# Convolutional linear attention on one core: sums over 257 adjoining columns, the chunk turned by two transfers, and re-ordered work at the start, at the first batch's end and in the tail

## The chip, the cores and the metric

The kernel runs on one core of a Trainium2 chip. TensorE (PE) does the matrix products; VectorE (DVE), ScalarE (ACT) and GpSimd (POOL) work on the results; SyncE (SP) issues nearly all transfers. The metric is the device time of one execution in microseconds, given as the median of several runs.

## The reference

For 16 images of 256 channels and 64 x 64 positions (N = 4096), fp32. `_gn` is a group norm over 32 groups of 8 channels, and the result is added to x:

```python
qkv = jnp.einsum('oc,bcn->bon', w_qkv, xf)
qkv = qkv.reshape(B, C, 3, N).transpose(0, 3, 1, 2)
q = jax.nn.relu(qkv[..., 0]); k = jax.nn.relu(qkv[..., 1]); v = qkv[..., 2]
v = jnp.concatenate([v, jnp.ones((B, N, 1), dtype=v.dtype)], axis=-1)
kv = jnp.einsum('bnc,bnv->bcv', k, v)
out = jnp.einsum('bnc,bcv->bnv', q, kv)
out = out[..., :-1] / (out[..., -1:] + EPS)
y = jnp.einsum('oc,bcn->bon', w_proj, out.transpose(0, 2, 1))
scale = bn_gamma / jnp.sqrt(bn_var + BN_EPS)
y = (y - bn_mean[:, None]) * scale[:, None] + bn_beta[:, None]
```

## The kernel before

The positions of all images are cut into 128 chunks (`NC`) of 512 columns, 8 to a batch (one image); a chunk has two units of 256 columns, so there are 256 units. Every fp16 operand is carried as a high and a low part, and each product is three matmuls: high by high, high by low, low by high.

Per unit PE does 12 matmuls of 256 columns for the keys (`keys`, L784 to L786), 12 for the sums k^T [x, 1] (`sums`, L803 to L805), 12 for the queries (`queries`, L823 to L825), and 6 of 512 columns for half the output rows of a chunk (`outputs`, L840 to L842). The sums take x turned, `xt`, where each of the two channel halves lies in a block of 128 columns with a column of ones behind it: L803 and L805 stream 258 columns in two pieces of 129, L804 256 in two pieces of 128. Once per batch the sums become the next weights: `sums_out` (DVE L673 to L682, ACT L459) and `queries_weights` (ACT L465, POOL L374 and L379) fill `bx`, one transposing transfer (`turn_between`, L309) turns it to `by`, and queries of the batch and `product` (L855 to L857) read that.

The program is written engine by engine, each with its own order, over slots s (one chunk) and halves i. Queries run `QLAG` = 10 slots behind the keys and outputs `OLAG` = 12 behind, so ten slots of queries and outputs alone stand at the end (the tail). PSUM has 8 banks: 0 and 1 hold the sums, 2 and 3 (4 and 5 too at first) the keys, 4 and 5 the queries, 6 and 7 the outputs; bank 7 also the product.

A query unit goes PE L823 to L825; ACT `q_relu` (L439, with the row sum, the denominator); DVE `denominators` (L649, L652); ACT `q_hi` (L448); DVE `q_lo` (L658). Only then is its bank free. SP turns the chunk (`turn_q`, L297) and PE takes it up in `outputs`; DVE `finish` (L668) adds it to x, to which ACT has added a bias (`add_bias`, L433, two chunks in each slot of `bias_at`), and SP stores it. At the end of DVE's order `q_lo` of unit 255 stands ahead of `finish` of outputs 248 to 255.

On SP a half issues, in this order, a store, `turn_q`, `turn_between`, `turn_x` (L289, x of the next chunk, one transfer of 16 blocks of 128 columns) and a load (L269). The program starts with the weights of the keys, 8 chunks of x, channel statistics on DVE (`channel_stats`, L592) as they land, the group statistics, and a first split of x into high and low in four halves of a chunk on ACT (L414) and DVE (`split_first`, L703); from then on POOL makes the low part (L359, L365).

Of the kernel before, what the change touches and what calls it, by code (L numbers as in the profile page):

```python
# [6 lines left out]
F16 = mybir.dt.float16  # L7
# [4 lines left out]
P = 128  # L12
# [4 lines left out]
TINY = 1e-30  # L17


def attention_program(nc, x, w_qkv, w_proj, gamma, beta, bn_mean, bn_var, out):  # L20
# [7 lines left out]
    P1 = P + 1  # L28
    TP = P + 16
# [44 lines left out]
    CASTS = 2 * (EARLY - 1)  # L74

# [9 lines left out]
    HALVES = half + 1  # L85

# [6 lines left out]
    with ctx:  # L93
# [20 lines left out]
        wide = late[:, 14 * C:14 * C + P]  # L114

        den = sb("den", [P, 2, 2])
        lifted = sb("lifted", [P, 2, 2])
        rden = sb("rden", [P, 2, 2])
# [49 lines left out]
        def ps_sum(h):  # L168
            return ps[:, h, 0:H * P1].rearrange("p (g c) -> p g c", g=H)
# [3 lines left out]

        def ps_q(unit):
            return ps[:, 4 + unit % 2, :].rearrange("p (n c) -> p n c", n=2)


        def turned(g):
            return qt[:, g % 2] if g < NC - NCH else xsp[:, g % SR]
# [43 lines left out]
        s_wqf = sem("s_wqf")  # L223
        s_rks = sem("s_rks")
# [24 lines left out]
        def split_count(g, i=1):  # L249
            return 2 * g + 1 + i if g < 2 else g + 3  # L250

        def half_of(i):
            return slice(i * CH // 2, (i + 1) * CH // 2)


        def weights_behind(b):
            return NCH * (b + 1) + (2 if b == 0 else 1)
# [4 lines left out]
        def _(sp):  # L262
# [20 lines left out]
            def turn_x(g):  # L283
# [41 lines left out]
            for half in range(HALVES):  # L325
# [18 lines left out]
            sp.wait_ge(s_last, 16 * H)  # L344

        @block.gpsimd
        def _(pool):
# [3 lines left out]
                                    base=0, pattern=[[-1, P]], channel_multiplier=1).then_inc(s_id, 1)  # L351
            def normalise(g, at=slice(0, CH)):
# [3 lines left out]
                if b and g - 1 == weights_behind(b - 1):  # L356
# [5 lines left out]
            def split_lo(g, i=1, at=slice(0, CH)):  # L362
                pool.wait_ge(s_xn, H * split_count(g, i))
                pool.wait_ge(s_xhi, split_count(g, i))
                nc.gpsimd.tensor_tensor(xsp[:, g % SR, 1, :, at], xn[:, :, at], xsp[:, g % SR, 0, :, at],  # L365
                                        ALU.subtract).then_inc(s_xlo, 1)

            def queries_weights(b):
# [7 lines left out]
                for h in range(H):  # L376
                    pool.wait_ge(s_wqf, H * b + h + 1)
# [4 lines left out]
            normalise(1, half_of(1))  # L382
            split_lo(1, 1, half_of(1))
# [8 lines left out]
        def _(act):  # L392
            A = nc.scalar
            for n, v in enumerate((gamma, beta, bn_mean, bn_var)):
                act.dma_start(bn[:, n, :], v.rearrange("(h p) -> p h", p=P),
                              allow_slow_non_contiguous=True).then_inc(s_w, 16)
            act.wait_ge(s_wt, 1)
            A.copy(wkh[:, :, :], ps_two(4)).then_inc(s_wthi, 1)
            act.wait_ge(s_bnv, 1)
            A.activation(bs[:, 1, :], bs[:, 0, :], ACT.Sqrt).then_inc(s_bnsqrt, 1)  # L400
            act.wait_ge(s_wt, 2)
# [521 lines left out]
```

## Time and profile before

| | us |
|---|---|
| median of 3 runs (1408.99 to 1411.83) | 1409.86 |
| the profiled execution's own time | 1411.05 |
| its span | 1409.2 |
| PE busy | 1375.4 (98%) |
| DVE busy | 975.0 (69%) |
| ACT busy | 887.3 (63%) |
| POOL busy | 511.2 (36%) |

A profile is one execution. Its span runs from the first instruction to the last; the execution's own time has 1.85 us more around it. A row of the timeline gives start, duration, engine, line, operation and shapes, and in brackets how long the engine was idle before it and what ended that. A matmul's listed duration includes the time to drain, so one that follows at once starts before the listed end of the one ahead; the time a matmul costs is the distance of two starts.

### The profile page before, as it was taken

To read this page: it belongs to the slowest core of one execution; us is meant where nothing else is said; L and a number is where in the kernel's file an instruction comes from. 1 tells how busy PE (TensorE), PEld (TensorE's weight loads), DVE (VectorE), ACT (ScalarE), POOL (GpSimd) and SP (SyncE) were. 2 spreads that over 40 slices of the span, in tenths; PEclk is the share of its full clock that TensorE was granted. 3 is DMA by queue.
4 is the path that set the end of the run, shared out by engine and by line. 5 is a ranking of instruction groups with operands and counts; after the bars stand their busy time and mean duration, and the time that the engine had idled before them with its cause. 6 is when DMAs were issued, how large, how long until landed. Compare 5 with 4: busy or idle time off the path is not lost.

```text
span 1409.2 us, 29655 instructions
## 1 busy us (share of the span) xinstructions
PE 1375.4 (98%) x10965; PEld 1071.9 (76%) x10965; DVE 975.0 (69%) x2239; ACT 887.3 (63%) x2298; POOL 511.2 (36%) x451
## 2 busy tenths in 40 slices
PE   4999999999999999999999999999999999999988
PEld 3877777777777777777777777777777777777754
DVE  7957767676676767767677676767767677664566
ACT  3557675757666565665666656576666666667574
POOL 2743434334343342533333343342433334343100
PEclk9999999999999999999999999999999999999999
DMA  8778988989899998999989899899998989776687
GB/s 279 152 167 180 218 201 199 214 181 232 196 207 211 193 213 194 213 206 195 213 189 226 196 203 203 201 214 200 205 208 194 220 190 219 185 170 150 131 177 197
DMA packets 637728, 279.82 MB, mean 199 GB/s; under 512 B 571024, under 2 KB 572048, under 8 KB 637584
## 3 DMA queue, kind: packets, MB, share of 16 engines
q1 hardware_dynamic: 636496, 277.92, 89.1%
q8 instruction: 87, 1.43, 0.4%
q14 instruction: 57, 0.47, 0.1%
q10 hardware_dynamic: 1088, 0.00, 0.0%
HBM read 68.16 MB, written 67.11 MB: 96 GB/s over the span
## 4 chain that ended last, share of the span: by engine, by line
PE 86%; ACT 1%; DVE 1%; DMA 0%; issue 0%; ACTq 0%; DVEq 0%
PE ps L823 7%; PE ps L824 7%; PE ps L825 7%; PE ps L840 7%; PE ps L842 7%; PE ps L841 7%; PE ps L803 7%; PE ps L805 7%; PE ps L804 7%; PE ps L784 7%; PE ps L785 7%; PE ps L786 7%; PE ps L855 0%; PE ps L857 0%; PE ps L856 0%; ACT ps L439 0%
## 5 line engine op out<-in xcount | busy, mean ns | idle before, releaser
L365 POOL TENSOR_TENSOR xsp<-xn,xsp 128x1024 f16<-128x1024 f32 (+1 forms) x127 | 269.1, 2119 | 662.0 <-ACT xsp L421 623.1
L448 ACT ACTIVATE late<-ps,rden 128x256 f16<-128x256 f32 x512 | 214.5, 470 | 281.3 <-DVE rden L652 280.3
L644 DVE SCALAR_TENSOR_TENSOR klo<-ps,khi 128x512 f16<-128x512 f32 x256 | 176.9, 691 | 210.5 <-ACT khi L427 210.3
L823 PE MATMUL ps<-by,xsp 128*128 128x256 f16 x1024 | 278.8, 272 | 5.8 <-DVE late L658 3.5
L803 PE MATMUL ps<-xt,khi 128*128 128x258 f16 x1024 | 279.5, 273 | 2.4 <-DVE klo L644 1.4
L784 PE MATMUL ps<-wkh,xsp 128*128 128x256 f16 x1024 | 280.2, 274 | 1.4 <-DVE xsp L703 1.4
L805 PE MATMUL ps<-xt,klo 128*128 128x258 f16 x1024 | 280.6, 274 | 0.0
L785 PE MATMUL ps<-wkl,xsp 128*128 128x256 f16 x1024 | 280.3, 274 | 0.0
L786 PE MATMUL ps<-wkh,xsp 128*128 128x256 f16 x1024 | 280.1, 274 | 0.0
L825 PE MATMUL ps<-by,xsp 128*128 128x256 f16 x1024 | 279.3, 273 | 0.0
L824 PE MATMUL ps<-by,xsp 128*128 128x256 f16 x1024 | 279.1, 273 | 0.0
L804 PE MATMUL ps<-xt,khi 128*128 128x256 f16 x1024 | 278.5, 272 | 0.0
L439 ACT ACTIVATE ps<-ps 128x256 f32<-128x256 f32 x512 | 192.0, 375 | 105.5 <-PE ps L825 104.5
L359 POOL TENSOR_SCALAR xn<-xs,gneg,grstd 128x512 f32<-128x512 f32 (+1 forms) x254 | 192.1, 765 | 148.1 <-DVEq L638 101.5
L658 DVE SCALAR_TENSOR_TENSOR late<-ps,rden,late 128x256 f16<-128x256 f32 x512 | 222.1, 475 | 7.6 <-ACT late L448 7.6
L649 DVE TENSOR_SCALAR lifted<-den,deps 128x2 f32<-128x2 f32 x256 | 105.1, 411 | 135.7 <-ACT ps L439 131.8
L668 DVE SCALAR_TENSOR_TENSOR xs<-ps,oscale,xs 128x512 f32<-128x512 f32 x256 | 191.6, 749 | 4.0 <-PE ps L842 3.7
L840 PE MATMUL ps<-late,mt 128*128 128x512 f16 x480 | 181.9, 379 | 0.0
L841 PE MATMUL ps<-late,mt 128*128 128x512 f16 x480 | 181.9, 379 | 0.0
L842 PE MATMUL ps<-late,mt 128*128 128x512 f16 x480 | 181.9, 379 | 0.0
L427 ACT ACTIVATE khi<-ps 128x512 f16<-128x512 f32 x256 | 152.8, 597 | 46.1 <-PE ps L786 45.5
L433 ACT ACTIVATE xs<-xs,obias 128x512 f32<-128x512 f32 x256 | 166.3, 720 | 0.0
(112 smaller groups left out, 1846.4 us busy)
## 6 DMA issues: line engine op xcount, KB each, us to landing
xs<-in_x SPq DMA_DIRECT2D x128, 512.0 KB, 4.5
out<-xs SPq DMA_DIRECT2D x127, 512.0 KB, 3.2
xt<-xsp SPq DMA_TRANSPOSE x128, 4.7
late<-late SPq DMA_TRANSPOSE x120, 4.5
late<-in_L_conv_w_qkv SPq DMA_DIRECT2D x3, 256.0 KB, 9.7
out<-xs SPq DMA_DIRECT2D x2, 256.0 KB, 3.0
late<-in_L_conv_w_proj SPq DMA_DIRECT2D x1, 256.0 KB, 10.7
by<-bx SPq DMA_TRANSPOSE x16, 4.7
```

What stands on the lines that cost most here:

```text
L784: T.matmul(k_out, x_hi[:, h, at], wkh[:, h, :], start=(h == 0), stop=False)
L785: T.matmul(k_out, x_hi[:, h, at], wkl[:, h, :], start=False, stop=False)
L786: last = T.matmul(k_out, x_lo[:, h, at], wkh[:, h, :], start=False, stop=(h == H - 1))
L803: T.matmul(ps_sum(h), kh, ones, start=(first and n == 0), stop=False)
L804: T.matmul(ps_sum(h)[:, :, 0:P], kh, lo, start=False, stop=False)
L805: last = T.matmul(ps_sum(h), kl, ones, start=False, stop=(final and n == 1))
L823: T.matmul(q_out, x_hi[:, h, at], wq[:, 0, h, :], start=(h == 0), stop=False)
L824: T.matmul(q_out, x_hi[:, h, at], wq[:, 1, h, :], start=False, stop=False)
L825: last = T.matmul(q_out, x_lo[:, h, at], wq[:, 0, h, :], start=False, stop=(h == H - 1))
L840: T.matmul(ps[:, 6 + i, :], mt[:, b % 2, h, 0, at], q_high, start=(h == 0), stop=False)
L841: T.matmul(ps[:, 6 + i, :], mt[:, b % 2, h, 0, at], q_low, start=False, stop=False)
L842: last = T.matmul(ps[:, 6 + i, :], mt[:, b % 2, h, 1, at], q_high, start=False, stop=(h == H - 1))
```

## The change

The sums: `xt` now has both channel halves side by side, 256 columns and the ones, so L803 and L805 stream 257 adjoining columns and L804 256. For that `xsp` is laid out with the channel half outside high and low, and `turn_x` issues two transfers of 8 blocks for each chunk.

The start: DVE loses the low part of the key weights (POOL makes it) and the variance of the batch norm, the negated mean follows the variance that ACT waits for, and a Newton step has three operations for four; chunk 0 is split in steps of 128, 128 and 256 columns; the four small vectors are loaded when chunk 4 of x has landed; the square root of the batch norm moves behind the first split.

The first batch's end: the low part of the first query weights is made on DVE, by way of bank 6, not on POOL, and the loads of chunks 16 to 21 are issued in slots 2 to 7, with none in slots 8 and 9.

The tail: query units from 236 on use four banks (2 to 5), ACT does `q_relu` of a unit ahead of `q_hi` of the one before, DVE `finish` ahead of the denominators; the last product goes to bank 0; the last output is made in two halves of 256 columns, each finished and stored alone. `bias_at` gives one chunk per slot, two in two of eight slots, and now runs to slot 137.

```diff
--- before
+++ after
-    P1 = P + 1
-    TP = P + 16
+    C1 = C + 1
+    TC = C + 16
...
-    for slot in range(BIASES, NC + 4):
+    for slot in range(BIASES, NC + OLAG):
         due = sum(len(chunks) for chunks in bias_at.values())
         if slot % NCH not in (0, NCH - 1):
-            bias_at[slot] = range(due, min(due + 2, slot - 1, NC))
+            bias_at[slot] = range(due, min(due + (2 if slot % NCH in (1, 4) else 1), NC))
...
+    load_at = {2 * (g - FIRST): (g,) for g in range(FIRST, FIRST + NCH)}
+    load_at.update({2 * (g - NCH - 4): (g,) for g in range(FIRST + NCH, XR)})
+    load_at.update({2 * (g - LEAD): (g,) for g in range(XR, NC)})
...
+    QR = 4
+    SPREAD = 2 * (NC - QLAG)
...
-        xsp = sb("xsp", [P, SR, 2, H, CH], F16)
+        xsp = sb("xsp", [P, SR, H, 2, CH], F16)
-        xt = sb("xt", [P, 2, 2, H, CB, TP], F16)
+        xt = sb("xt", [P, 2, 2, CB, TC], F16)
...
         def ps_sum(h):
-            return ps[:, h, 0:H * P1].rearrange("p (g c) -> p g c", g=H)
+            return ps[:, h, 0:C1]
...
         def ps_q(unit):
-            return ps[:, 4 + unit % 2, :].rearrange("p (n c) -> p n c", n=2)
+            bank = 4 + unit % 2 if unit < SPREAD or unit % QR < 2 else unit % QR
+            return ps[:, bank, :].rearrange("p (n c) -> p n c", n=2)
+        def ps_m(b):
+            return ps_two(7 if b < B - 1 else 0)
+        def ps_last(n):
+            return ps[:, 7 - 7 * n, 0:CH // 2]
...
+        steps = [(0, 0, P), (0, P, CH // 2), (0, CH // 2, CH), (1, 0, CH // 2), (1, CH // 2, CH)]
...
         def weights_behind(b):
-            return NCH * (b + 1) + (2 if b == 0 else 1)
+            return NCH * (b + 1) + 1
...
                 if g == NC - 1:
-                    for h in range(H):
-                        sp.wait_ge(s_out, H * g + h + 1)
-                        sp.dma_start(od[b, :, h, bass.ds(j * CH, CH)], xs[:, g % XR, h]).then_inc(s_last, 16)
+                    sp.wait_ge(s_out, H * g + 1)
+                    sp.dma_start(od[b, :, 0, bass.ds(j * CH, CH)], xs[:, g % XR, 0]).then_inc(s_last, 16)
+                    for n in range(2):
+                        sp.wait_ge(s_out, H * g + 2 + n)
+                        sp.dma_start(od[b, :, 1, bass.ds(j * CH + n * CH // 2, CH // 2)],
+                                     xs[:, g % XR, 1, n * CH // 2:(n + 1) * CH // 2]).then_inc(s_last, 16)
...
-                sp.dma_start_transpose(xt[:, g % 2].rearrange("p l h n c -> p (l h n) c")[:, :, 0:P],
-                                       xsp[:, g % SR].rearrange("p l h c -> p (l h c)")
-                                       ).then_inc(s_xt[g % 2], 16)
+                for h in range(H):
+                    sp.dma_start_transpose(xt[:, g % 2].rearrange("p l n c -> p (l n) c")[:, :, h * P:(h + 1) * P],
+                                           xsp[:, g % SR, h].rearrange("p l n -> p (l n)")).then_inc(s_xt[g % 2], 16)
...
-                if i == 0 and FIRST + s < EARLY:
-                    load(FIRST + s)
-                if i == 0 and EARLY <= s + LEAD < NC:
-                    load(s + LEAD)
+                for g in load_at.get(half, ()):
+                    load(g)
...
+            nc.gpsimd.tensor_tensor(wkl[:, :, :], wk32[:, :, :], wkh[:, :, :], ALU.subtract).then_inc(s_wtlo, 1)
...
-                if g >= NCH and g == weights_behind(g // NCH - 1):
+                if g >= 2 * NCH and g == weights_behind(g // NCH - 1):
                     queries_weights(g // NCH - 1)
...
+            act.wait_ge(s_wt, 1)
+            A.copy(wkh[:, :, :], ps_two(4)).then_inc(s_wthi, 1)
+            A.copy(wk32[:, :, :], ps_two(4)).then_inc(s_wk32, 1)
+            act.wait_ge(s_load[NCH // 2], 16)
             for n, v in enumerate((gamma, beta, bn_mean, bn_var)):
...
-            act.wait_ge(s_bnv, 1)
-            A.activation(bs[:, 1, :], bs[:, 0, :], ACT.Sqrt).then_inc(s_bnsqrt, 1)
...
                     uq = 2 * (s - QLAG) + i
+                    if u > 2 * NC and uq < 2 * NC:
+                        q_relu(uq)
                     if 0 <= uq - 1 < 2 * NC:
                         q_hi(uq - 1)
...
-                    if 0 <= uq < 2 * NC:
+                    if 0 <= uq < 2 * NC and u <= 2 * NC:
                         q_relu(uq)
...
-            def keys_weights():
-                dve.wait_ge(s_wthi, 1)
-                V.tensor_tensor(wkl[:, :, :], ps_two(4), wkh[:, :, :], ALU.subtract).then_inc(s_wtlo, 1)
...
-                    step(V.tensor_scalar(gneg[:, b % 2, :], gback[:, 0, 0:2 * H:2], -1.0, None, ALU.mult))
                     V.scalar_tensor_tensor(gvar[:, :], gback[:, 0, 1:2 * H:2], GN_EPS, gback[:, 1, 0:2 * H:2],
                                            ALU.add, ALU.add).then_inc(s_gvar, 1)
+                    step(V.tensor_scalar(gneg[:, b % 2, :], gback[:, 0, 0:2 * H:2], -1.0, None, ALU.mult))
...
+                if u == 2 * NC - 1:
+                    for n in range(2):
+                        at = slice(n * CH // 2, (n + 1) * CH // 2)
+                        dve.wait_ge(s_o, u + 1 + n)
+                        V.scalar_tensor_tensor(xs[:, g % XR, h, at], ps_last(n), oscale[:, h:h + 1],
+                                               xs[:, g % XR, h, at], ALU.mult, ALU.add).then_inc(s_out, 1)
+                    return
...
+                if b == 0:
+                    dve.wait_ge(s_ksr, 1)
+                    for h in range(H):
+                        V.tensor_scalar(ps_two(6)[:, h, :], wnq[:, h, :], ksr[:, h:h + 1], None, ALU.mult
+                                        ).then_inc(s_wq32, 1)
...
+                if b == 0:
+                    for h in range(H):
+                        dve.wait_ge(s_wq32, h + 1)
+                        dve.wait_ge(s_wqhi, h + 1)
+                        V.scalar_tensor_tensor(bx[:, 1, 1, :, h, :], ps_two(6)[:, h, :].rearrange(
+                            "p (i c) -> p i c", i=H), 1.0, bx[:, 1, 0, :, h, :], ALU.mult, ALU.subtract
+                            ).then_inc(s_wqlo, 1)
...
+                    if 0 <= uo < 2 * NC and u > 2 * NC:
+                        finish(uo)
-                    if 0 <= uq < 2 * NC:
+                    if 0 <= uq < 2 * NC and u <= 2 * NC + 1:
                         denominators(uq)
-                    if 0 <= uo < 2 * NC:
+                    if uq + 1 < 2 * NC and u > 2 * NC:
+                        denominators(uq + 1)
+                    if 0 <= uo < 2 * NC and u <= 2 * NC:
                         finish(uo)
...
-                    pe.wait_ge(s_xt[g % 2], 16 * (g // 2 + 1))
+                    pe.wait_ge(s_xt[g % 2], 16 * H * (g // 2 + 1))
...
-                    ones = xt[:, g % 2, 0, :, 2 * i + n, 0:P1]
-                    lo = xt[:, g % 2, 1, :, 2 * i + n, 0:P]
+                    ones = xt[:, g % 2, 0, 2 * i + n, 0:C1]
+                    lo = xt[:, g % 2, 1, 2 * i + n, 0:C]
...
-                if u >= 2:
+                if u < 2:
+                    pe.wait_ge(s_klo, WIDE - 1 + u)
+                elif u < SPREAD + 2:
                     pe.wait_ge(s_qlo, u - 1)
+                elif u < SPREAD + QR:
+                    pe.wait_ge(s_klo, 2 * NC)
                 else:
-                    pe.wait_ge(s_klo, WIDE - 1 + u)
+                    pe.wait_ge(s_qlo, u - QR + 1)
...
-    step(V.tensor_tensor(t1, r, r, ALU.mult))
-    step(V.tensor_tensor(t2, t1, v, ALU.mult))
-    step(V.tensor_scalar(t1, t2, -0.5, 1.5, ALU.mult, ALU.add))
-    step(V.tensor_tensor(res, r, t1, ALU.mult))
+    step(V.scalar_tensor_tensor(t1, r, -0.5, v, ALU.mult, ALU.mult))
+    step(V.tensor_tensor(t2, t1, r, ALU.mult))
+    step(V.scalar_tensor_tensor(res, t2, 1.5, r, ALU.add, ALU.mult))
```

On DVE, behind the sums of the first batch (`ksum`, `ksr`, `rks` are small vectors, `bx` the weights to be turned), before:

```order
L644 SCALAR_TENSOR_TENSOR klo<-ps,khi 128x512 x2
L673 TENSOR_SCALAR ksum<-ps 128x2
L676 SCALAR_TENSOR_TENSOR ksr<-ps,rho 128x2
L679 RECIPROCAL rks<-ksum 128x2
L682 SCALAR_TENSOR_TENSOR bx<-ps,rks,bx 128x2x128 x2
L592 BN_STATS bst<-xs 128x6 x2
```

and now:

```order
L674 SCALAR_TENSOR_TENSOR klo<-ps,khi 128x512 x2
L710 TENSOR_SCALAR ksum<-ps 128x2
L713 SCALAR_TENSOR_TENSOR ksr<-ps,rho 128x2
L716 RECIPROCAL rks<-ksum 128x2
L720 TENSOR_SCALAR ps<-wnq,ksr 128x256 x2
L724 SCALAR_TENSOR_TENSOR bx<-ps,rks,bx 128x2x128 x2
L730 SCALAR_TENSOR_TENSOR bx<-ps,bx 128x2x128 x2
L622 BN_STATS bst<-xs 128x6 x2
```

Four instructions (L720, L730) have come to DVE, in place of POOL's four of L374 and L379.

On SP around that batch's transfer (`by<-bx`), before:

```order
L269 DMA xs<-in_x 128x2x512
L289 DMA_TRANSPOSE xt<-xsp 128x16x128
L269 DMA xs<-in_x 128x2x512
L309 DMA_TRANSPOSE by<-bx 128x16x128
L289 DMA_TRANSPOSE xt<-xsp 128x16x128
L269 DMA xs<-in_x 128x2x512
```

and now:

```order
L294 DMA xs<-in_x 128x2x512
L318 DMA_TRANSPOSE xt<-xsp 128x8x128 x2
L337 DMA_TRANSPOSE by<-bx 128x16x128
L318 DMA_TRANSPOSE xt<-xsp 128x8x128 x4
L294 DMA xs<-in_x 128x2x512
```

The load ahead of `by<-bx` is gone, and each turn of x has become two.

On ACT, the last instructions (`ps,den<-ps` is `q_relu`, `late<-ps,rden` is `q_hi`, `xs<-xs,obias` is `add_bias`), before:

```order
L439 ACTIVATE ps,den<-ps 128x256 x2
L448 ACTIVATE late<-ps,rden 128x2x128 x2
L439 ACTIVATE ps,den<-ps 128x256 x2
L448 ACTIVATE late<-ps,rden 128x2x128 x2
L93 UNCONDITIONAL_BRANCH
```

and now:

```order
L470 ACTIVATE ps,den<-ps 128x256 x2
L479 ACTIVATE late<-ps,rden 128x2x128 x2
L464 ACTIVATE xs<-xs,obias 128x512 x4
L479 ACTIVATE late<-ps,rden 128x2x128 x2
L101 UNCONDITIONAL_BRANCH
```

The bias of chunks 126 and 127 now stands between the last two `q_hi`; before, the last bias was that of chunk 127 in slot 130.

## Rows read from the trace of the kernel before

**Rows 1.** By stretch: busy PE, PEld, DVE, ACT, POOL (instructions); PEclk, DMA share, GB/s.

```profile
80.00:100.00 20.00, 17.77 (x148) 14.97 (x146) 9.16 (x18) 10.49 (x28) 5.26 (x6) 0.91 0.68 149
...
400.00:600.00 200.00, 200.00 (x1610) 156.70 (x1609) 141.08 (x320) 128.01 (x335) 78.43 (x69) 1.00 0.95 207
```

**Rows 2.** Timeline of PE, one half slot: the first matmul of each kind.

```profile
405.60 0.27 PE L784 MATMUL ps<-wkh,xsp 128*128 128x256 f16 x1
...
406.91 0.27 PE L803 MATMUL ps<-xt,khi 128*128 128x258 f16 x1
...
408.24 0.27 PE L823 MATMUL ps<-by,xsp 128*128 128x256 f16 x1
...
409.54 0.38 PE L840 MATMUL ps<-late,mt 128*128 128x512 f16 x1
...
410.84 0.27 PE L784 MATMUL ps<-wkh,xsp 128*128 128x256 f16 x1
```

**Rows 3.** Timeline of the start.

```profile
18.76 0.58 ACT L402 COPY late<-ps 128x512 f32<-128x512 f32 x1 [5.74 <-PE ps L768]
...
24.57 0.37 PE L784 MATMUL ps<-wkh,xsp 128*128 128x256 f16 x1 [1.39 <-DVE xsp L703]
...
25.95 5.91 SPq L289 DMA_TRANSPOSE xt<-xsp  x2
...
30.74 0.28 PE L803 MATMUL ps<-xt,khi 128*128 128x258 f16 x1
```

**Rows 4.** Timeline of the tail.

```profile
1338.62 0.27 PE L823 MATMUL ps<-by,xsp 128*128 128x256 f16 x1
...
1348.29 2.55 ACT L433 ACTIVATE xs<-xs,obias 128x512 f32<-128x512 f32 x4
...
1391.61 0.27 PE L823 MATMUL ps<-by,xsp 128*128 128x256 f16 x1
...
1393.12 0.37 ACT L439 ACTIVATE ps<-ps 128x256 f32<-128x256 f32 x1 [0.40 <-PE ps L825]
...
1394.48 0.84 ACT L448 ACTIVATE late<-ps,rden 128x256 f16<-128x256 f32 x2 [0.50 <-DVE rden L652]
...
1397.03 0.38 PE L840 MATMUL ps<-xsp,mt 128*128 128x512 f16 x1 [1.35 <-DVE xs L668]
...
1405.00 0.75 DVE L668 SCALAR_TENSOR_TENSOR xs<-ps,oscale,xs 128x512 f32<-128x512 f32 x1 [0.54 <-PE ps L842]
```

**Rows 5.** Timeline behind the first batch's sums (SPq is SP's queue).

```profile
72.79 0.17 DVE L679 RECIPROCAL rks<-ksum 128x2 f32<-128x2 f32 x1
...
73.56 0.88 DVE L682 SCALAR_TENSOR_TENSOR bx<-ps,rks,bx 128x256 f16<-128x256 f32 x2 [0.60 <-ACT bx L459]
...
73.78 0.90 ACT L465 ACTIVATE bx<-wnq,ksr 128x256 f16<-128x256 f32 x2
...
75.23 1.30 POOL L379 TENSOR_TENSOR bx<-xn,bx 128x256 f16<-128x256 f32 x2
...
76.60 3.63 SPq L309 DMA_TRANSPOSE by<-bx  x1
...
82.47 0.28 PE L823 MATMUL ps<-by,xsp 128*128 128x256 f16 x1 [2.23 <-DMA by<-bx]
...
83.75 0.42 PE L825 MATMUL ps<-by,xsp 128*128 128x256 f16 x1
...
86.94 0.32 PE L786 MATMUL ps<-wkh,xsp 128*128 128x256 f16 x1
```

**Rows 6.** Waits of PE, 20 to 1338 us (in total, times, longest).

```profile
PE ps L803 <- DVE klo L644: 1.4, 2, 1.0
...
PE ps L803 <- DVE bx L682: 1.0, 1, 1.0
```

**Rows 7.** Waits of SP's queue (in total, times, longest).

```profile
SPq L281 <- DVE xs L668: 252.4, 108, 5.4
SPq L297 <- DVE late L658: 245.2, 128, 6.4
```

More of the change, by code:

```diff
@@ L50, in attention_program @@
     bias_at = {}
-    for slot in range(BIASES, NC + 4):
+    for slot in range(BIASES, NC + OLAG):
         due = sum(len(chunks) for chunks in bias_at.values())
         if slot % NCH not in (0, NCH - 1):
-            bias_at[slot] = range(due, min(due + 2, slot - 1, NC))
+            bias_at[slot] = range(due, min(due + (2 if slot % NCH in (1, 4) else 1), NC))
+        assert sum(len(chunks) for chunks in bias_at.values()) >= min(slot - OLAG + 2, NC)
     assert sum(len(chunks) for chunks in bias_at.values()) == NC
@@ L74, in attention_program @@
     CASTS = 2 * (EARLY - 1)
+    load_at = {2 * (g - FIRST): (g,) for g in range(FIRST, FIRST + NCH)}
+    load_at.update({2 * (g - NCH - 4): (g,) for g in range(FIRST + NCH, XR)})
+    load_at.update({2 * (g - LEAD): (g,) for g in range(XR, NC)})
+    assert sum(len(chunks) for chunks in load_at.values()) == NC - FIRST
     LAST_SUMS = 2 * (NC + QLAG - NCH)
@@ L223, in attention_program @@
         s_wqf = sem("s_wqf")
+        s_wq32 = sem("s_wq32")
+        s_wk32 = sem("s_wk32")
         s_rks = sem("s_rks")
@@ L245, in attention_program, with split_count @@
         SMALL_LOADS = 4
[L249 to L253, printed above, removed]
+        steps = [(0, 0, P), (0, P, CH // 2), (0, CH // 2, CH), (1, 0, CH // 2), (1, CH // 2, CH)]
+        def split_count(g, i=1, n=1):
+            if g < 2:
+                return 1 + [step[0::2] for step in steps].index((g, (2 * i + n + 1) * P if g == i == 0 else (i + 1) * CH // 2))
+            return g + 1 + len(steps) - 2
         def weights_behind(b):
-            return NCH * (b + 1) + (2 if b == 0 else 1)
+            return NCH * (b + 1) + 1
         block = ctx.enter_context(nc.Block())
@@ L413, in split_hi @@
                 for h in range(H):
-                    last = A.activation(xsp[:, g % SR, 0, h, at], xs[:, g % XR, h, at], ACT.Identity,
+                    last = A.activation(xsp[:, g % SR, h, 0, at], xs[:, g % XR, h, at], ACT.Identity,
                                         bias=gshift[:, b % 2, h:h + 1], scale=grstd[:, b % 2, h:h + 1])
@@ L469, in product_hi @@
                 act.wait_ge(s_m, b + 1)
-                A.activation(mt[:, b % 2, :, 0, :], ps_two(7), ACT.Copy, scale=1.0 / (SPLIT * SPLIT)
+                A.activation(mt[:, b % 2, :, 0, :], ps_m(b), ACT.Copy, scale=1.0 / (SPLIT * SPLIT)
                              ).then_inc(s_mhi, 1)
             group_std(0)
-            for g in range(2):
-                for i in range(2):
-                    split_hi(g, i, half_of(i))
+            for g, first, end in steps:
+                split_hi(g, slice(first, end))
             for s in range(NC + OLAG):
@@ L695, in split_first @@
             def split_first(n):
-                g, i = divmod(n, 2)
-                at = half_of(i)
+                g, first, end = steps[n]
+                at = slice(first, end)
                 for h in range(H):
@@ L709, in _ @@
                 channel_stats(g)
-                if g == 1:
-                    keys_weights()
-                if g == 3:
-                    batch_variance()
             for stage in group_stats(0):
                 stage()
-            for n in range(3):
+            for n in range(len(steps) - 1):
                 split_first(n)
@@ L772, in keys @@
                 g, i = divmod(u, 2)
-                if i == 0 or g < 2:
-                    pe.wait_ge(s_xlo, split_count(g, i))
+                if (i == 0 or g == 1) and u > 0:
+                    pe.wait_ge(s_xlo, split_count(g, i if g < 2 else 1))
                 if u >= WIDE:
@@ L803, in sums @@
                         T.matmul(ps_sum(h), kh, ones, start=(first and n == 0), stop=False)
-                        T.matmul(ps_sum(h)[:, :, 0:P], kh, lo, start=False, stop=False)
+                        T.matmul(ps_sum(h)[:, 0:C], kh, lo, start=False, stop=False)
                         last = T.matmul(ps_sum(h), kl, ones, start=False, stop=(final and n == 1))
@@ L837, in outputs @@
                 at = slice(i * P, (i + 1) * P)
+                if u == 2 * NC - 1:
+                    for n in range(2):
+                        for h in range(H):
+                            q_high, q_low = [turned(g)[:, l, h, n * CH // 2:(n + 1) * CH // 2] for l in range(2)]
+                            T.matmul(ps_last(n), mt[:, b % 2, h, 0, at], q_high, start=(h == 0), stop=False)
+                            T.matmul(ps_last(n), mt[:, b % 2, h, 0, at], q_low, start=False, stop=False)
+                            last = T.matmul(ps_last(n), mt[:, b % 2, h, 1, at], q_high, start=False,
+                                            stop=(h == H - 1))
+                        last.then_inc(s_o, 1)
+                    return
                 for h in range(H):
@@ L848, in product @@
                     pe.wait_ge(s_pvlo, 1)
-                else:
+                elif b < B - 1:
                     pe.wait_ge(s_out, 2 * (NCH * (b + 1) + 2 - OLAG))
```

74 lines of the change are left out of this document (42 added, 32 removed).

## The prediction

> **What bounds the kernel now.** I read the busy time by stretch first, then PE's timeline of one half slot, then PE's waits in order of time, and at each wait the timelines of the engines behind it. In the middle PE is busy for all of 200 us, at the full of its two clock levels (2.4 GHz, granted 1.00), with the DMA engines at a share of 0.95 [rows 1]. A half slot is 12 matmuls for the keys (1.31 us), 12 for the sums (1.33), 12 for the queries (1.30) and 6 for the outputs (1.30): 5.24 us [rows 2]. 256 of them are 1341.4 us; 16 products of 12 matmuls at 1.31 / 12 each add 21.0. The first key matmul starts at 24.57 [rows 3] and the last output has been added up to 1405.00, with 4.2 us of finishing and storing behind it [rows 4]. So 1405.00 - 24.57 - 1362.4 = 18.0 us in which PE waited or ran at its lower clock level (1.2 GHz). The change can win a piece of these 18 us, of the two ends, and of the sums' 1.33; nothing else is on the path.
>
> **The change, part by part** (against the profiled execution, 1411.05 us).
>
> *Start: -0.5 us.* PE's first key matmul came 1.39 us after PE had run dry, but the next thing, the first sums at 30.74, follows the transfer that turns chunk 0, issued at 25.95: 4.79 us [rows 3]. That transfer, not the first key, sets when PE goes on, since keys that start earlier end up waiting for it. Its issue needs all of chunk 0 split. Off DVE's chain ahead of it go two small operations (0.17 us each by their like, L679 [rows 5], 0.2 with the hand-over), so -0.4; the 0.7 us of key weights may count or not, for x lands chunk by chunk meanwhile. The split takes three steps instead of two (+0.25, an estimate), and the switch of ACT's function now stands behind the copy that ends at 18.76 + 0.58 [rows 3]. The chunk then takes two transfers. Bounds of the second: nothing, since the bytes are the same, to 4.79 if it began when the first had landed. Two whole turns were issued in 5.91 us, hence overlapped [rows 3]; I take 0.3. From -1.1 (loads sooner, small vectors out of the way) + 0.3 + 0.25 I get -0.5; ends -1.5 and +1.0, or +4 with a serial second transfer.
>
> The Trainium skill, DMA: Bandwidth & Descriptors, Rules for kernel authors, says that two transfers to disjoint partition halves only serialize and that one should be used (here the halves are of the columns), and its section on the anatomy of one DMA puts a fixed cost of about 2.0 us on each, measured for transfers issued from GpSimd. With that figure, an estimate, in place of my 0.3 the sum would come out 1.7 us higher; the row with two turns in 5.91 us speaks for less.
>
> *First batch's end: -2.0 and -1.6 us.* Queries of batch 0 waited 2.23 us for `by` (82.47), which was issued at 76.60, when POOL's four instructions had ended at 75.23 + 1.30 [rows 5]. Now DVE goes on from 72.79 + 0.17 with two products into PSUM, two `bx` as before and two subtractions. The new four have no row; nearest are DVE's own `bx`, 0.88 for two, of like size. Three pairs end at 75.60, and ACT's part (73.78 + 0.90) is in time. That is 0.9 sooner. The transfer took 5.8 us from its issue, which alone lasted 3.63 behind a load; that load is moved away, and a turn without one took 4.79 [rows 3]. 75.65 + 4.79 = 80.4, where PE runs dry at 80.24. So 2.0 of the 2.23 us go (ends -0.9, if it still takes 5.8, and -2.2). What is queued behind on DVE, statistics and two key units, moves back by 1.8 us; PE has the other key banks until then.
>
> After that wait PE ran 1.3 us at the full level, then at the lower one: from 83.75 to 86.94 a matmul of 256 columns is listed with 0.42 instead of 0.27 us [rows 5], and the granted clock of that stretch is 0.91 [rows 1]. 3.2 us at half speed are 1.6 us lost. An idle time of 1.35 us (at 1397.03) has no such sequel [rows 4], so without the wait I take all of it (ends 0 and -1.6).
>
> *From 100 to 160 us: -1.4 us.* PE waits 1.4 us for the low part of the keys and 1.0 for `bx` of the second batch [rows 6]; behind these are full orders on ACT and DVE, where ACT has four bias instructions (2.55 us [rows 4]) in nearly every slot of that stretch. Halving that and taking one Newton step out should free more than half; ends 0 and -2.4. Later batches show no wait of this kind, so nothing is won there.
>
> *Sums: -2.0 us.* A unit of sums takes 0.02 to 0.03 us more than one of keys or queries, though it streams only 16 columns more, 16 x 1.31 / 3072 = 0.007 us [rows 2]. One end: only the columns count, 8 fewer per unit, 0.0034 x 256 = -0.9. The other: all of 0.025 but 8 columns is due to the two pieces, 0.0216 x 256 = -5.5. I take -2.0, nearer to the first, because 257 is as odd a length as 129 was.
>
> The Trainium skill, TensorE: Matmul & The Clock Gate, Back-to-back issue gap, has columns over 2.4 plus 2.5 ns and no term for pieces. By it the sums would win 0.9 us and the whole 1.1 less; the row of 1.33 is longer than it allows.
>
> *Tail: 0.0 us.* From the first query of the tail to the last PE takes 52.99 us [rows 4] for 19 x 1.31 + 16 x 1.30 + 1.31 = 47.0 of work (three of the 19 half slots have no outputs): 6.0 of waits, mostly for a query bank. Four banks and the early `q_relu` take the latency out, but ACT gets more to do here: 10 chunks of bias instead of 3, at 2.55 / 2 = 1.28 us. A unit costs ACT 0.86 (1393.12 to 1394.48 less the 0.50 waited) and 0.84, 1.70 in all [rows 4]. 19 units, 8 of the biases, and 2.4 for `bx` and the product (a pair is 0.90 [rows 5]) are 44.9 us, against PE's 47.0: it fits on the mean, but not behind the double biases of slots 129 and 132. Followed unit by unit, query 248 waits 1.6 us, 244 and 252 0.3 each; the last query starts 3.8 sooner.
>
> Then the last pair of biases (slot 137) stands between `q_hi` of 254 and of 255. Before, `q_hi` of 255 began 2.87 us after the last query's start, and output 250 followed it by 2.55 (1397.03), since DVE has `q_lo` of 255 ahead of `finish` of 248, for which output 250 waits. Now it is 1.51 to `q_relu`, 0.8 for it, 0.75 for `q_hi` of 254, 2.5 for the biases: 5.5. That gives back 2.6 of the 3.8. PE stands idle for some 4.1 us ahead of output 250, more than the 2.23 after which its clock fell, so I add the same 1.6. The last output in halves saves half of DVE's 0.75, 0.4. Together -3.8 + 2.6 + 1.6 - 0.4 = 0.0; ends -4.6 (the bias costs nothing there) and +1.5.
>
> At nothing go: POOL's low part of the key weights (POOL idle until the first split), the bias elsewhere (ACT is busy 128 of 200 us [rows 1]), the two transfers per chunk in the middle. There SP waits 252.4 + 245.2 us for its work [rows 7], 3.9 per chunk, which covers a second issue of at most 2.95 (5.91 / 2). If that cover is gone, `turn_q` and the outputs are late next.
>
> Sum: -0.5 - 2.0 - 1.6 - 1.4 - 2.0 + 0.0 = -7.5, hence 1403.55 for the profiled execution. The median of the runs shown, 1409.86, lies 1.19 below it, so the forecast is **1402.4 us**.
>
> **The rivals.** 0.2% or 2.8 us is about what can be told from no change, so the borders are 1407.0 and 1412.7.
>
> *The tail is won too.* If ACT keeps ahead, so that the last biases cost nothing, 4.2 us more go: 1398.2. For it: ACT's 44.9 against 47.0. Against: the place of the last pair in ACT's order. 0.17.
>
> *The first batch's wait stays.* If `by` lands no sooner (DVE late, or the two turns before it still in the queue), 2.0 and 1.6 come back: 1406.0. For it: SP's issue of 3.63 us shows a full queue. Against: the missing load. 0.13.
>
> *Slower: the turns by halves fill the DMA engines.* They are at 0.95 in the middle, which leaves 0.52 us per slot of 10.48. A turn moves 512 KB, 2.5 us at the 207 GB/s of that stretch [rows 1]. From 0.6 of a whole for each half (+0.5 per chunk) the transfers set the pace; at 0.65 it is 0.24 x 128 = 31 us, 1433. That is also how the skill's rule above, on serializing halves, would work in this kernel. For it: the share. Against: the same bytes in the same 128-column blocks, and shares that include waiting. 0.07.
>
> *Nothing adds up.* The new layout brings small waits in the first 150 us that eat the gain: 1409. 0.05.
>
> **How the numbers follow.** The forecast has 0.58. Faster by over 0.2% (below 1407.0): forecast 0.55 of that, 0.17, and 0.12 of the first batch's case, 0.84. Within 0.2%: 0.09. Slower by over 0.2%: 0.07. The range takes in the bounds of the sums and of the tail on the low side and the first batch's case on the high side: 1397.0 to 1406.8.
>
> **What would show it.** Right: L803's successor starts 0.109 to 0.110 us after it; the wait ahead of the first queries is below 0.5 us and no 0.42 us matmuls follow; a PE wait of about 4 us stands behind the last query, ended by DVE's `finish`, with ACT's biases ahead of the last `q_hi`, and slower matmuls after it. Wrong: PE waits on DMA in the middle, or a DMA share of 1.0 there; or no idle time ahead of output 250, which would be the tail won.

## The result, and the profile after

The changed kernel takes **1403.7 us** (median of 5 runs, 1401.85 to 1404.91), the kernel before 1409.86 beside it: a ratio of 0.9947, 95% interval 0.9936 to 0.9958 (the quotient of the two medians alone is 0.9956, near the upper end of the interval). That is faster by more than 0.2%, 1.3 us above the forecast and inside the range. The profiled execution took 1404.91 us, its span 1403.1, against 1411.05 and 1409.2: 6.1 us less, as in the medians.

Busy time by stretch, columns as in [rows 1]:

```profile
20.00:40.00 20.00, 17.18 (x109) 13.08 (x108) 16.94 (x45) 12.17 (x23) 11.17 (x11) 0.91 0.76 191
80.00:100.00 20.00, 19.89 (x182) 17.55 (x181) 10.30 (x22) 12.13 (x33) 5.86 (x6) 1.00 0.85 149
400.00:600.00 200.00, 200.00 (x1609) 157.20 (x1608) 140.34 (x320) 129.19 (x338) 78.43 (x69) 1.00 0.96 206
1380.00:1400.00 20.00, 16.39 (x84) 8.04 (x81) 11.48 (x25) 7.05 (x20) 0.00 (x0) 0.91 0.74 199
```

From 80 to 100 us PE is busy for 19.89 us at a granted 1.00, where it had 17.77 at 0.91. In exchange 20 to 40 us now shows 0.91. The middle is what it was: PE never idle, DMA share 0.96.

The start, timeline of PE and SP's queue:

```profile
23.68 0.37 PE L837 MATMUL ps<-wkh,xsp 128*128 128x256 f16 x1 [0.47 <-DVE xsp L752]
...
26.16 2.73 SPq L318 DMA_TRANSPOSE xt<-xsp  x2
...
31.31 0.28 PE L856 MATMUL ps<-xt,khi 128*128 128x257 f16 x1 [2.13 <-DMA xt<-xsp]
...
32.35 0.42 PE L856 MATMUL ps<-xt,khi 128*128 128x257 f16 x1
...
35.72 0.27 PE L837 MATMUL ps<-wkh,xsp 128*128 128x256 f16 x1
```

The first key comes 0.89 us sooner than in [rows 3], the first sums 0.57 later: the turn of chunk 0 was issued 0.21 later and landed after 5.15 us instead of 4.79. So PE waits 2.13 us, and from 32.35 to 35.72 its matmuls are listed with 0.42 us, half pace (the lower of its two levels, 1.2 of 2.4 GHz), which loses 3.37 / 2 = 1.7 us.

In the kernel before, PE had no such wait: its keys, the first 21 matmuls of them at half pace (24.57 to 28.79), lasted until the turn had landed. A row of its timeline, and its stretch from 20 to 40 us:

```profile
28.58 0.42 PE L785 MATMUL ps<-wkl,xsp 128*128 128x256 f16 x1
```

```profile
20.00:40.00 20.00, 18.61 (x129) 14.69 (x128) 17.88 (x42) 12.52 (x22) 11.51 (x12) 1.00 0.87 225
```

The granted clock reads 1.00 there and does not show these slow first keys, so the listed durations have to be read beside it.

Behind the first batch's sums, the rows that answer to [rows 5]:

```profile
74.72 0.86 DVE L720 TENSOR_SCALAR ps<-wnq,ksr 128x256 f32<-128x256 f32 x2
...
76.27 0.79 DVE L730 SCALAR_TENSOR_TENSOR bx<-ps,bx 128x256 f16<-128x256 f32 x2
...
77.19 3.18 SPq L337 DMA_TRANSPOSE by<-bx  x1
...
82.40 0.28 PE L880 MATMUL ps<-by,xsp 128*128 128x256 f16 x1
```

The three pairs on DVE take 2.3 us from 74.72 on (2.6 forecast), and the first queries at 82.40 show no wait and no half pace. The tail, which answers to [rows 4]:

```profile
1333.37 0.27 PE L880 MATMUL ps<-by,xsp 128*128 128x256 f16 x1
...
1385.34 2.55 ACT L464 ACTIVATE xs<-xs,obias 128x512 f32<-128x512 f32 x4
...
1387.79 0.83 ACT L479 ACTIVATE late<-ps,rden 128x256 f16<-128x256 f32 x2
...
1389.44 1.40 DVE L705 SCALAR_TENSOR_TENSOR xs<-ps,oscale,xs 128x512 f32<-128x512 f32 x2
...
1390.33 0.38 PE L907 MATMUL ps<-xsp,mt 128*128 128x512 f16 x1 [3.07 <-DVE xs L705]
...
1391.19 0.63 PE L907 MATMUL ps<-xsp,mt 128*128 128x512 f16 x1
...
1391.41 7.37 SPq L309 DMA_DIRECT2D out<-xs  x3
...
1399.45 1.04 DVE L702 SCALAR_TENSOR_TENSOR xs<-ps,oscale,xs 128x256 f32<-128x256 f32 x2
```

The last pair of biases stands ahead of the last `q_hi` (1387.79), DVE's `q_lo` and `finish` follow, and output 250 waits 3.07 us; matmuls of 512 columns then are listed with 0.63 instead of 0.38 us. The last result is there at 1400.49 (L702), 2.6 us before the span's end, and the stores of the three chunks ahead are issued by 1398.78.

### The profile page after: what moved, and what is told of

Same layout as the page of the kernel before. It is cut to its first block, busy times and chain, and to the rows that moved or that the text cites. A ratio compares the mean times of both kernels' runs of the same rounds, so it can differ in the third digit from the quotient of the medians.

```text
span 1403.1 us, 29801 instructions
## 1 busy us (share of the span) xinstructions
PE 1373.4 (98%) x10971; PEld 1076.5 (77%) x10971; DVE 967.9 (69%) x2229; ACT 887.1 (63%) x2301; POOL 509.2 (36%) x448
## 4 chain that ended last, share of the span: by engine, by line
PE 86%; ACT 2%; DMA 1%; DVE 0%; issue 0%; ACTq 0%; DVEq 0%
PE ps L907 7%; PE ps L909 7%; PE ps L908 7%; PE ps L880 7%; PE ps L882 7%; PE ps L881 7%; PE ps L856 7%; PE ps L857 7%; PE ps L858 7%; PE ps L837 7%; PE ps L839 7%; PE ps L838 7%; DMA xsp<-late 1%; ACT xs L464 1%; ACT late L479 1%; ACT ps L470 0%
## 5 line engine op out<-in xcount | busy, mean ns | idle before, releaser
L856 PE MATMUL ps<-xt,khi 128*128 128x257 f16 x1024 | 279.7, 273 | 3.4 <-DMA xt<-xsp 2.1
L858 PE MATMUL ps<-xt,klo 128*128 128x257 f16 x1024 | 279.8, 273 | 0.0
L679 DVE TENSOR_SCALAR lifted<-den,deps 128x2 f32<-128x2 f32 x256 | 101.6, 397 | 134.7 <-ACT ps L470 130.1
```

Of the source, the lines that this page charges most:

```text
L856: T.matmul(ps_sum(h), kh, ones, start=(first and n == 0), stop=False)
L858: last = T.matmul(ps_sum(h), kl, ones, start=False, stop=(final and n == 1))
```

## The experiments

Each kernel was timed beside the kernel before, whose median moved between 1409.9 and 1411.0 us, so ratios to it are compared; the changed kernel's is 0.9947.

**The layout alone** (kernel before, `xsp`, `xt` and `ps_sum` as changed):

```diff
-            return ps[:, h, 0:H * P1].rearrange("p (g c) -> p g c", g=H)
+            return ps[:, h, 0:C1]
...
+                for h in range(H):
+                    sp.dma_start_transpose(xt[:, g % 2].rearrange("p l n c -> p (l n) c")[:, :, h * P:(h + 1) * P],
+                                           xsp[:, g % SR, h].rearrange("p l n -> p (l n)")).then_inc(s_xt[g % 2], 16)
```

> The kernel before with the new layout alone: sums of 257 columns in one piece, chunks of x turned by two transfers; start, loads, biases and tail as before. Theory (the sums' gain is their pieces and stands by itself): a unit of sums goes from 1.328 to 1.317 us, 256 x 0.011 = -2.9; the first turn lands some 0.4 us later, +0.4; in all -2.5, about 1407.4 us. Rival 1 (the second transfer costs a wait at the start long enough for the lower clock, as in the changed kernel): -2.9 + 2.3 = -0.6, about 1409.3. Rival 2 (the second transfer delays the turns at the batches' ends): above 1409.9, with PE waits ended by DMA after 100 us.

**Two transfers alone** (kernel before, its old layout):

```diff
+                for l in range(2):
+                    sp.dma_start_transpose(xt[:, g % 2, l].rearrange("p h n c -> p (h n) c")[:, :, 0:P],
+                                           xsp[:, g % SR, l].rearrange("p h c -> p (h c)")
+                                           ).then_inc(s_xt[g % 2], 16)
```

> The kernel before with one edit: each chunk of x is turned by two transfers (high parts, low parts) in its old layout. It prices the second transfer by itself. Theory: the first sums come 0.4 us later (issue to landing 5.15 instead of 4.79) and nothing else changes: +0.4, 1410.3 us. Rival 1 (two transfers make PE wait over 2 us at the start and lower its clock): +2, 1411.9. Rival 2 (it costs in the middle too, where the DMA engines are at 0.95): +3 or more, with PE waits ended by the turned x.

Measured: the layout 1408.01 us, ratio 0.9981 (0.9972 to 0.9990); the two transfers 1409.8 us, 0.9993 (0.9985 to 1.0002). Two waits of PE that both kernels share with the one before, the first sums of the second batch and a query of the tail, span the middle. In the timeline of the kernel before:

```profile
151.37 0.28 PE L803 MATMUL ps<-xt,khi 128*128 128x258 f16 x1 [0.96 <-DVE bx L682]
...
1344.68 0.28 PE L823 MATMUL ps<-by,xsp 128*128 128x256 f16 x1 [0.69 <-DVE late L658]
```

With the layout alone:

```profile
82.53 0.28 PE L825 MATMUL ps<-by,xsp 128*128 128x256 f16 x1 [2.11 <-DMA by<-bx]
...
151.63 0.28 PE L805 MATMUL ps<-xt,khi 128*128 128x257 f16 x1 [0.99 <-DVE bx L684]
...
1342.72 0.28 PE L825 MATMUL ps<-by,xsp 128*128 128x256 f16 x1 [0.70 <-DVE late L660]
```

With two transfers alone:

```profile
82.54 0.28 PE L824 MATMUL ps<-by,xsp 128*128 128x256 f16 x1 [1.70 <-DMA by<-bx]
...
149.99 0.28 PE L804 MATMUL ps<-xt,khi 128*128 128x258 f16 x1 [0.96 <-DVE bx L683]
...
1343.31 0.28 PE L824 MATMUL ps<-by,xsp 128*128 128x256 f16 x1 [0.69 <-DVE late L659]
```

The distances are 1193.31, 1191.09 and 1193.32 us. The piece is worth 2.22 us over this stretch, the second transfer 0.01: it is hidden in the middle, as the prediction had it. 1193 of the 1341 us of half slots make 2.22 into some 2.5 for all sums. In PE's timeline from 400 to 520 us a unit of sums takes 1.317 us in one piece and 1.328 in two. By their ratios the two kernels come out 0.2 and 1.4 us better than expected, the first within its interval, the second just outside (its +0.4 us would be a ratio of 1.0003); behind the 1.70 us of the second no half pace followed (granted 1.00 from 80 to 100 us), behind the 2.11 of the first it did (0.91).

**Start, first remedy:** work put into PE's wait.

```diff
-            half = unit + 2
+            half = max(unit + 2, 3)
```

> The changed kernel with one edit: the first two units of sums both stand in half slot 3, so that PE has the keys of chunk 1's second half ahead of them while chunk 0 is being turned. Theory (the start loses 2.13 us of waiting and, by that wait, 1.7 us of half pace): PE waits about 1.0 us (for POOL's split, which ended at 30.2) and then has no half pace: -1.1 - 1.7 = -2.8, about 1400.9 us. Rival 1 (the half pace is the start's own and comes whatever the wait): -1.1, 1402.6. Rival 2 (the wait moves to the keys of chunk 2): about 0, 1403.7.

**Start, second remedy:** chunk 0 split in two steps, as before.

```diff
-        steps = [(0, 0, P), (0, P, CH // 2), (0, CH // 2, CH), (1, 0, CH // 2), (1, CH // 2, CH)]
+        steps = [(0, 0, CH // 2), (0, CH // 2, CH), (1, 0, CH // 2), (1, CH // 2, CH)]
```

> The changed kernel with chunk 0 split in two steps as before, not three. Theory (keys that start sooner only lengthen PE's wait for the first turn, and the long wait brings the half pace): the first key comes 0.9 us later, the turn 0.25 sooner, the wait ahead of the first sums falls from 2.1 to about 1.0 us and no half pace follows: -0.25 - 1.7 = -2.0, about 1401.7 us. Rival 1 (the half pace is the start's own): -0.2, 1403.5. Rival 2 (keys later cost their 0.9): +0.9, 1404.6.

Measured: 1401.61 us, ratio 0.9935 (0.9921 to 0.9948), and 1401.74 us, 0.9937 (0.9925 to 0.9950). The intervals overlap the changed kernel's; both medians lie some 2 us lower, by the ratios 1.7 and 1.4. PE's timeline with two steps:

```profile
22.50 0.37 PE L837 MATMUL ps<-wkh,xsp 128*128 128x256 f16 x1 [0.96 <-DVE xsp L752]
...
29.57 0.28 PE L856 MATMUL ps<-xt,khi 128*128 128x257 f16 x1 [1.42 <-DMA xt<-xsp]
```

With the work put in between:

```profile
30.12 0.66 PE L819 MATMUL ps<-ident,late 128*128 128x128 f32 x4 [1.15 <-DVE late L597]
...
1387.74 0.59 PE L907 MATMUL ps<-xsp,mt 128*128 128x512 f16 x1 [3.11 <-DVE xs L705]
```

The wait is 1.42 and 1.15 us, in both kernels the granted clock from 20 to 40 us is 1.00, and no matmul behind the wait is listed at half pace. With the work put in between, the wait is not the one that the theory named: PE waits for DVE's `late` (L597, the projection's weights, done at 30.07), and POOL's split is done at 29.97, 0.1 us before. The first remedy brings output 250 2.59 us sooner than in the changed kernel (1387.74 against 1390.33), near the 2.8 expected, but the span only 1.6: its half pace at the end lasted longer (granted 0.83 from 1380 to 1400 us, against 0.91).

**First batch, loads as before:**

```diff
-    load_at = {2 * (g - FIRST): (g,) for g in range(FIRST, FIRST + NCH)}
-    load_at.update({2 * (g - NCH - 4): (g,) for g in range(FIRST + NCH, XR)})
-    load_at.update({2 * (g - LEAD): (g,) for g in range(XR, NC)})
+    load_at = {2 * (g - FIRST): (g,) for g in range(FIRST, EARLY)}
+    load_at.update({2 * (g - LEAD): (g,) for g in range(EARLY, NC)})
```

> The changed kernel with the loads of x in their slots of before (one in each slot, also ahead of the transfer that turns bx of batch 0); the DVE products stay. Theory (the load ahead of that transfer delayed its landing by about 1 us): a wait of 0.8 to 1.2 us comes back ahead of the first queries, no half pace: +1.0, 1404.7 us. Rival 1 (the load was all of it): a wait over 2 us and the half pace, +3.6, 1407.3. Rival 2 (the load cost nothing): no change, 1403.7.

**First batch, low query weights on POOL as before:**

```diff
-                if b > 1 and g - 1 == weights_behind(b - 1):
+                if b and g - 1 == weights_behind(b - 1):
...
-                if b == 0:
-                    for h in range(H):
-                        dve.wait_ge(s_wq32, h + 1)
```

> The changed kernel with the low part of batch 0's query weights computed on POOL again, as before; the loads stay moved. Theory (of the 2.23 us wait ahead of the first queries the DVE products took 0.9 away): a wait of 0.9 to 1.2 us comes back, no half pace with it: +1.0, 1404.7 us. Rival 1 (the DVE products were all of it): a wait over 2 us and the half pace, +3.6, 1407.3. Rival 2 (the moved loads were all of it): no change, 1403.7.

Measured: 1405.52 us, 0.9967 (0.9955 to 0.9980), and 1402.76 us, 0.9947 (0.9935 to 0.9960). With the loads as before:

```profile
74.66 0.58 SPq L293 DMA_DIRECT2D xs<-in_x  x1
75.34 4.32 SPq L336 DMA_TRANSPOSE by<-bx  x1
...
81.88 0.28 PE L879 MATMUL ps<-by,xsp 128*128 128x256 f16 x1 [2.14 <-DMA by<-bx]
```

With POOL:

```profile
76.06 2.30 SPq L337 DMA_TRANSPOSE by<-bx  x1
...
80.51 0.28 PE L868 MATMUL ps<-by,xsp 128*128 128x256 f16 x1 [0.62 <-DMA by<-bx]
...
1388.62 0.38 PE L895 MATMUL ps<-xsp,mt 128*128 128x512 f16 x1 [3.03 <-DVE xs L705]
```

Rival 1 of the loads holds in its mechanism: with one load of 512 KB issued 0.68 us ahead, `by` lands 6.54 us after its issue, and the whole wait is back, with 0.91 granted from 80 to 100 us (of its +3.6 us, 1.8 show in the medians and 2.8 in the ratios). DVE's products alone win nothing here: counted from the first vector of the sums (`ksum`), `by` is issued after 3.45 us instead of 3.99 in the kernel before and there for PE after 9.99 instead of 9.86. With POOL and the loads moved it lands 4.45 us after its issue, the transfer is issued later, 0.62 us of wait is left without half pace, and the ratio is the changed kernel's. So the moved loads were most of this gain, and DVE's products took the rest of the wait, 0.6 us. Of the eight other runs that keep both edits, seven show 0.16 to 0.40 us of this wait.

**Biases as before:**

```diff
-            bias_at[slot] = range(due, min(due + (2 if slot % NCH in (1, 4) else 1), NC))
+            bias_at[slot] = range(due, min(due + 2, slot - 1, NC))
```

> The changed kernel with the biases placed as before: two chunks in every slot until they have caught up, three in the tail. Theory (the spread biases are what freed 1.2 us of PE's waits for the keys' low part between 120 and 150 us): waits of 1.04 and 0.36 us come back there, +1.1; in the tail no pair stands in slot 137, PE ends earlier, and the chained stores keep all but 0.5 of that: in all +0.6, about 1404.3 us. Rival (the waits were freed by the shorter Newton step and stay away): -0.5, 1403.2.

Measured: 1402.94 us, 0.9944 (0.9931 to 0.9956). In PE's timeline the longer wait for the keys' low part (`klo`) is back, the other is shorter than in the kernel before:

```profile
131.40 0.28 PE L856 MATMUL ps<-xt,khi 128*128 128x257 f16 x1 [1.05 <-DVE klo L674]
...
136.98 0.27 PE L856 MATMUL ps<-xt,khi 128*128 128x257 f16 x1 [0.17 <-DVE klo L674]
```

With a third wait of 0.19 us at 124.96, these waits add up to 1.41 us, as much as the 1.40 in [rows 6]; the changed kernel has 0.17. So the gain here is that of the spread biases, and nothing of it is left for the shorter Newton step. The tail pays this back: output 250 waits 1.54 us there, not 3.07.

**The last biases earlier**, and **the last stores not chained** (each store waits for the landing of the one before it), each alone and together:

```diff
-            bias_at[slot] = range(due, min(due + (2 if slot % NCH in (1, 4) else 1), NC))
+            bias_at[slot] = range(due, min(due + (2 if slot % NCH in (1, 4) or slot in (50, 58) else 1), NC))
...
-                if g:
+                if 0 < g < NC - 4:
                     sp.wait_ge(s_store, 16 * g)
```

> The changed kernel with two more chunks of bias in the middle (slots 50 and 58), so that none is left for slot 137. Theory (the last pair of biases stands between the last two steps of ACT, makes the wait of 3.07 us ahead of output 250 and so the half pace behind it): the wait shrinks by 2.55 to some 0.5 us, and 1.5 us of half pace go: -4.1, about 1399.6 us. Rival 1 (the next thing in DVE or the last turn of q ends the wait as late): under -1. Rival 2 (the half pace at the end comes without the wait): -2.6, 1401.1.

Measured, biases alone: 1403.09 us, 0.9950 (0.9938 to 0.9963). My theory of the moment fell: no gain. The tail in the timeline of DVE and SP's queue, and SP's wait (in total, times, longest):

```profile
1387.40 0.38 PE L907 MATMUL ps<-xsp,mt 128*128 128x512 f16 x1 [1.40 <-DVE xs L705]
...
1390.57 6.26 SPq L309 DMA_DIRECT2D out<-xs  x3
...
1394.83 1.04 DVE L702 SCALAR_TENSOR_TENSOR xs<-ps,oscale,xs 128x256 f32<-128x256 f32 x2
...
1397.39 1.51 SPq L303 DMA_DIRECT2D out<-xs  x2
```

```profile
SPq L308 <- DMA out<-xs: 4.9, 2, 2.5
```

PE did gain: its wait fell to 1.40 us, no half pace followed, and the last result was there at 1395.87 instead of 1400.49. But the stores of the chunks ahead were still waiting for each other, and the end came 5.3 us behind the last result instead of 2.6 (the expectations put this second distance at 3.1). They wait 4.9 us in the changed kernel too, but there they are issued by 1398.78, before the last result; here it is 1396.83, after it. Hence the other two runs.

> The changed kernel with one edit: the last four stores do not wait for the store before. It is the other half of the pair with the early biases. Theory (the chained stores are done before the last result as long as PE waits 3 us ahead of output 250): no change, 1403.7 us, and the last store issued as soon as its result is there. Rival (the chain costs 2 us in the changed kernel too): -2, 1401.7.

> The changed kernel with two edits: the biases done by slot 134, and the last four stores not chained; the start is left as in the changed kernel. Theory (the early biases do give the tail back what the prediction said they take, and the chained stores alone hid it): the last result some 4.0 us sooner and the end 3.1 us behind it, -3.5 to -4.5, about 1399.7 us. Rival 1 (the bias costs nothing, and what the combination of three edits won came from the start alone): -0.6, 1403.1. Rival 2 (only the 2.55 of the bias, since the half pace comes and goes whatever the wait): -2.5, 1401.2.

Measured: the stores alone 1402.24 us, 0.9946 (0.9933 to 0.9958), no change; both together 1399.86 us, **0.9924** (0.9911 to 0.9938), 3 to 4 us better than either edit alone. With both:

```profile
1387.14 0.38 PE L907 MATMUL ps<-xsp,mt 128*128 128x512 f16 x1 [1.40 <-DVE xs L705]
...
1390.26 3.41 SPq L309 DMA_DIRECT2D out<-xs  x3
...
1394.57 1.04 DVE L702 SCALAR_TENSOR_TENSOR xs<-ps,oscale,xs 128x256 f32<-128x256 f32 x2
...
1395.08 0.89 SPq L303 DMA_DIRECT2D out<-xs  x2
```

The stores of the chunks ahead are out after 3.41 us, and the end comes 2.4 us behind the last result (1395.61, span 1398.0). Up to output 250 this profile and that of the biases alone stand alike (1387.14 and 1387.40), so what separates them lies behind it. Two delays lay beside each other, and only taking both away shows either.

**Put together:** first remedy of the start, early biases, free stores; then the second remedy too.

> The changed kernel with three edits: the first two units of sums both in half slot 3 (as in the run before with that edit), the biases done by slot 134, and the last four stores no longer each waiting for the store before it. Theory (start, last biases and chained stores are three separate costs, the third hidden until the second is gone): 2.6 us sooner up to the outputs of the tail, 2.9 for the wait ahead of output 250, 1.5 of half pace, and the stores follow the last result by 3.1 us as in the changed kernel: -7.0, about 1396.7 us. Rival 1 (the stores are bound by their own issue and transfer, not by the chained waits): the end comes 5.3 us behind the last result, -4.6, about 1399.1. Rival 2 (the start's gain is given back in the tail): -4.4, 1399.3, with the first query of the tail as late as in the changed kernel.

> The three edits that were the best together so far (two units of sums in half slot 3, early biases, last stores not chained) and chunk 0 split in two steps instead of three. Theory (with keys of chunk 1 ahead of the first sums the wait is POOL's split, which the two steps bring 0.25 sooner, and the first key does not count): -0.2 to -0.5 against the same without it, about 1398.2 us. Rival 1 (the two remedies of the start add up): -2, 1396.5. Rival 2 (keys later cost their 0.9 once the wait is filled): +0.9, 1399.4.

Measured: 1398.49 us, **0.9910** (0.9895 to 0.9925), and 1398.07 us, 0.9910 (0.9896 to 0.9923), the best here. The first falls 1 to 2 us short of its theory: the wait ahead of output 250 stops at 1.40 us, since DVE has the `q_lo` of two units (1.87 us) ahead of `finish`, and I had counted on 0.5. The two remedies of the start show no sign of adding up (0.4 us in the medians, nothing in the ratios, where 2 would be the sum), as the theory of the second said; PE's wait of 1.15 us is there in both, ended by DVE's L597 as above.

## Why the prediction was right, and where it was not

| term | predicted | profiled execution |
|---|---|---|
| start | -0.5 | +2.25 (0.57 later, 1.7 of half pace) |
| first batch's wait | -2.0 | -2.2 |
| its half pace | -1.6 | -1.6 |
| 100 to 160 us | -1.4 | -1.2 (2.36 less 1.15) |
| sums | -2.0 | -2.5 |
| tail | 0.0 | -0.85 (70.58 to 69.73 from its first query to the span's end) |
| sum | -7.5 | -6.1 |

- **Start: the step that failed.** "That transfer, not the first key, sets when PE goes on, since keys that start earlier end up waiting for it" was right, and the chain behind it was left out: sooner keys and a later turn made a wait of 2.13 us, and the prediction, which priced the half pace behind a wait of 2.23 us in one place and behind 4.1 in another, did not ask for it here. Both remedies take that wait to some 1.4 us or less, and no half pace follows. Of the transfer's landing, 0.3 was right (0.36). The +2.25 is one execution, though. In the seven profiles with this start the first sums come between 29.92 and 31.55, 30.6 in the mean against 30.74 in the kernel before: DVE's statistics go on, after a wait for x, at 7.41 us in the earliest, 8.92 in the latest and 8.61 in the one of the table. The wait of 2.09 to 2.13 us is in all seven, the half pace behind it in four. So the 0.57 lies within this spread; what the prediction lacked is the wait and, at times, the 1.7 behind it.
- **First batch: right in sum, wrong in its parts.** The prediction gave 0.9 us to DVE's products and about 1.0 to the missing load. Loads as before bring 2.14 us back, POOL as before 0.62, and the issue of `by` still lasts 3.18 us with no load ahead, so that its 3.63 was not the load's alone. The rival in which this wait stays did not come.
- **100 to 160 us: right,** and it is the biases, by which the `klo` waits fall from 1.40 to 0.17 us; the wait for `bx` of the second batch stays (0.96 and 0.98).
- **Sums: mechanism right, mis-sized.** "I take -2.0, nearer to the first": the layout alone shows -2.5. The Trainium skill, TensorE: Matmul & The Clock Gate, Back-to-back issue gap, knows only columns, by which, as an estimate, 0.9 us would have been won; the measurement says that two pieces of 129 cost more than one of 257, beyond the one column.
- **Tail: right step by step.** The last query starts 48.99 us after the first (49.2 predicted), output 250 at 56.96 (57.2), a wait of about 4 us was 3.07, and the half pace came with 0.63. That the biases of slot 137 cause it is shown by the runs without them. No run takes the four banks or the early `q_relu` away: that they bring the last query 4 us sooner is read from the timeline alone. What was missed lay behind it: the chained stores would have kept the rival "tail won" from its 1398.2; with both edits it is 1399.86.
- **Transfers filling the DMA engines:** excluded by 1193.31 against 1193.32 us. The Trainium skill, DMA: Bandwidth & Descriptors, Rules for kernel authors, holds that halves only serialize; here the pair's landing was 0.4 to 0.6 us later (5.40 us after the issue at 25.55 in the run with two transfers alone). The fixed cost of about 2.0 us that the Trainium skill, same title, Anatomy of one DMA, gives for each transfer, measured for transfers issued from GpSimd, would, as an estimate, have made it 2.0.
- **The total: near by some luck.** The start's miss of 2.75 us is half made up by the tail, the sums and the first batch, which won 0.85, 0.5 and 0.2 us more than forecast.

## What to carry to other kernels

An edit that starts PE sooner in front of a transfer it then waits for buys a longer wait; ask what the engine does after that wait, not only how long it is, and fill it with work that is ready. A transfer that the bottleneck engine waits for should have nothing large issued just ahead of it in its queue. At the end of a kernel, look at the stores before calling a compute wait the bound: an edit without effect may have won its time under a second, parallel delay.

## What was not expected

PE's clock did not answer to a wait alone. In these traces, 16 waits between 2.09 and 3.11 us after PE had been running at full pace were followed by half-pace matmuls 12 times; no wait of 1.70 us or less in the same places was. The run with POOL had 3.03 us ahead of output 250 and its matmuls stayed at 0.38 us, granted 1.00; the changed kernel had 3.07 and came to 0.63. The same start, with 2.09 us, ended at a granted 0.91 in the run with early biases and at 1.00 in the one with the free stores beside them. What decides between these is open. It moves single executions by 1.5 us or so, about as much as the remedies of the start win over the changed kernel. That they win is therefore read from the profiles: none of the four with a remedy has the half pace at the start, against four of the seven without.
